# One four-bank ACTIVATE for each unit's exponentials in a four-layer graph network

**Trace summary.** One profiled execution on the slowest core, in us unless ns is written; L12 is line 12 of the kernel. 1 busy time (PEld: TensorE's weight loads), 2 busy tenths in 40 slices (PEclk: granted clock), 3 DMA queues, 4 the chain that ended last, 5 costly groups with the idle time before them and its releaser, 6 DMA issues.

```text
span 301.7 us, 4355 instructions; the slowest of 8 cores (295.7 to 301.7 us)
## 1 busy us (share of the span) xinstructions
PE 240.2 (80%) x1534; PEld 173.8 (58%) x1534; DVE 196.2 (65%) x468; ACT 151.0 (50%) x267; POOL 82.0 (27%) x102
## 2 busy tenths in 40 slices
PE   6687883969879659488897769998959989758994
PEld 6253221223224148377786559996748878547883
DVE  2529995488976964779963497932085442388964
ACT  1145562475865440338784366655521231537894
POOL 3214599353942320500543001421000000000111
PEclk9689798697989978869999778999979999997998
DMA  6983450003220000000000000000000000000011
GB/s 124 282 304 103 144 176 4 0 12 104 97 70 2 0 0 3 0 0 0 2 1 3 0 0 0 2 0 2 0 1 0 2 0 0 0 2 1 5 33 35
DMA packets 4757, 11.43 MB, mean 38 GB/s; under 512 B 384, under 2 KB 2560, under 8 KB 4608
## 3 DMA queue, kind: packets, MB, share of 16 engines
q1 hardware_dynamic: 4736, 11.16, 12.2%
HBM read 10.63 MB, written 0.52 MB: 37 GB/s over the span
## 4 chain that ended last, share of the span: by engine, by line
PE 42%; DVE 18%; issue 15%; POOL 10%; DMA 6%; ACT 6%; SPq 1%; DVEq 0%; POOLq 0%; ACTq 0%
PE psum L635 10%; PE psum L384 9%; DMA later<-in_later 5%; PE psum L366 5%; DVE gat_t L256 4%; DVE gat_y L240 3%; DVE att_wt L997 2%; PE psum L499 2%; PE psum L819 2%; PE psum L861 2%; POOL later L1196 2%; POOL att_recB L1177 2%; POOL att_total L1187 2%; PE psum L838 2%; PE psum L880 2%
## 5 line engine op out<-in xcount | busy, mean ns | idle before, releaser
L997 DVE SCALAR_TENSOR_TENSOR att_wt<-att_wt,clip_high 128x1024 f32<-128x1024 f32 x32 | 47.8, 1532 | 11.3 <-ACT att_wt L912 9.0
L912 ACT ACTIVATE att_wt<-psum 128x1024 f32<-128x1024 f32 x32 | 31.0, 1021 | 29.0 <-PE psum L861 28.9
L366 PE MATMUL psum<-ident,gat_pr 128*128 128x128 f32 x192 | 27.7, 291 | 11.1 <-ACT gat_pr L318 11.0
L384 PE MATMUL psum<-gat_H,gat_prT 128*128 128x128 f32 x256 | 33.2, 285 | 0.1
L635 PE MATMUL psum<-fc_H,clip_high 128*128 128x257 f32 x128 | 30.4, 394 | 3.3 <-DVE clip_high L533 3.3
L122 POOL TENSOR_TENSOR ln_rstd<-ln_var_eps,minus_half 128x1 f32<-128x1 f32 (+2 forms) x22 | 19.4, 882 | 46.9 <-DVE ln_var_eps L109 46.9
L384 PEld LDWEIGHTS psum<-gat_H,gat_prT 128*128 128x128 f32 x256 | 31.6, 201 | 0.5 <-ACT gat_prT L325 0.2
L366 PEld LDWEIGHTS psum<-ident,gat_pr 128*128 128x128 f32 x192 | 22.8, 149 | 13.9 <-ACT gat_pr L318 13.8
L635 PEld LDWEIGHTS psum<-fc_H,clip_high 128*128 128x128 f32 x128 | 25.0, 198 | 7.5 <-issue 3.7
L318 ACT ACTIVATE gat_pr<-gat_t,gat_shift 128x1024 f32<-128x1024 f32 x16 | 18.4, 1148 | 15.1 <-DVE gat_shift L260 9.5
L325 ACT ACTIVATE gat_prT<-psum 128x1024 f32<-128x1024 f32 x24 | 24.3, 1013 | 1.5 <-PE psum L366 1.5
(11 more groups left out here) (148 smaller groups left out, 440.4 us busy)
## 6 DMA issues: line engine op xcount, KB each, us to landing
adj<-in_adjT SPq DMA_DIRECT2D x8, 512.0 KB, 9.2
adj<-in_adj SPq DMA_DIRECT2D x8, 512.0 KB, 3.3
later<-in_later SPq DMA_DIRECT2D x1, 1484.0 KB, 15.9
x<-in_x SPq DMA_DIRECT2D x2, 256.0 KB, 3.9
out_x<-x SPq DMA_DIRECT2D x4, 128.0 KB, 1.8
first<-in_first SPq DMA_DIRECT2D x1, 193.0 KB, 4.8
```

Of the source, the lines that this page charges most:

```text
L366: last = pe.transpose(self.turned(t)[:, j * P:(j + 1) * P], self.m["pr"][:, t % 3, j * P:(j + 1) * P], self.w["ident"])
L384: last = pe.matmul(self.acc(t), self.m["prT"][:, t % 2, j * P:(j + 1) * P], self.H[:, j, 0:F], start=(j == 0), stop=(j == NT - 1))
L912: act.activation(self.wt[:, u % WT_RING, 2 * p:2 * p + 2, :], self.scores[:, 2 * p:2 * p + 2, :], ACT.Exp, scale=SCORE_SCALE).then_inc(sel ...
L997: dve.scalar_tensor_tensor(out=wt, in0=wt, scalar=CLIP_LO, in1=self.clip_high[:, c:c + 1, k * HALF:(k + 1) * HALF].broadcast_to([P, 2, HALF]),
```

**Timings so far.**

- time, median of 3 runs: 301.12 us (300.65 to 302.42)
- the profiled execution: its own time: 303.48 us
- its span on the slowest core, core 0: 301.7 us
- spans of the 8 cores: 295.7 to 301.7 us
- mean granted TensorE clock of the cores: 0.907 to 0.931
- PE busy: 240.2 us (80%)
- DVE busy: 196.2 us (65%)
- ACT busy: 151.0 us (50%)
- POOL busy: 82.0 us (27%)

**Task.**

```python
h = jnp.maximum(_layernorm(x, axis=-1), 0.0)
x = x + _L0_gnn_ref(h, adj, ...)
...
def _L0_gnn_ref(x, adj_matrix, ...):          # N = 1024, H = 4 heads, Dh = 32
    q = (x @ Wq.T + bq).reshape(B, N, H, Dh).transpose(0, 2, 1, 3)   # k and v likewise
    scores = jnp.einsum('bhnd,bhjcd->bhnjc', q, kc) / jnp.sqrt(jnp.asarray(Dh, dtype=q.dtype))
    scores = jnp.clip(scores, -10.0, 10.0)
    scores = jnp.where(mask == 0, jnp.asarray(-10.0, scores.dtype), scores)
    attn = jax.nn.softmax(scores, axis=-1)
    ctx = jnp.einsum('bhnjc,bhjcd->bhnd', attn, vc)
    ...
```

**Modification.** One ACTIVATE over all four banks (128x2048) takes the place of two over two banks each (128x1024). The semaphore `exp_made` now rises once in a unit, and the three places that wait for it count by units. Both clips of a unit stay separate instructions, and both wait for the one ACTIVATE.

```diff
@@ tensor_last_O
         if source == 0:
-            pe.wait_ge(self.exp_made, 2 * UNITS)
+            pe.wait_ge(self.exp_made, UNITS)
@@ tensor_scores
         if u > 0:
-            pe.wait_ge(self.exp_made, 2 * u)
+            pe.wait_ge(self.exp_made, u)
@@ scalar_exp
-        for p in range(2):
-            act.wait_ge(self.qk_done, u + 1)
-            if u >= WT_RING:
-                act.wait_ge(self.pv_done, u - WT_RING + 1)
-            act.activation(self.wt[:, u % WT_RING, 2 * p:2 * p + 2, :], self.scores[:, 2 * p:2 * p + 2, :], ACT.Exp,
-                           scale=SCORE_SCALE).then_inc(self.exp_made, 1)
+        act.wait_ge(self.qk_done, u + 1)
+        if u >= WT_RING:
+            act.wait_ge(self.pv_done, u - WT_RING + 1)
+        act.activation(self.wt[:, u % WT_RING, :, :], self.scores, ACT.Exp, scale=SCORE_SCALE).then_inc(self.exp_made, 1)
@@ vector_clip
-        dve.wait_ge(self.exp_made, 2 * u + p + 1)
+        dve.wait_ge(self.exp_made, u + 1)
```

**Predicted.** The prediction took a chain through TensorE, VectorE, ScalarE and GpSimd, no engine alone, to pace the attention. It summed -0.4 + 0.8 + 0.9 = +1.3 us, from 301.1 to 302.4 us, with 300.4 to 304.4 us in 8 of 10 cases.

**Outcome.** Slower: a run takes 0.95% more time than it did.

The changed kernel takes 304.04 us (median, 303.72 to 304.56), and the one before 301.12 us (300.65 to 302.42) in the runs beside it. A sixth run of the kernel before, 311.62 us, was in a slower state that any kernel falls into at times, and it is left out, as such runs are in all ratios that follow. The ratio is 1.0095 with a 95% interval of 1.0067 to 1.0123, so the change costs 0.95%, about 2.9 us. In the profiled execution the spans of the eight cores are 299.9 to 302.8 us (before: 295.7 to 301.7), and the mean of the eight rose from 298.2 to 301.4 us.

What follows compares the result with a forecast made beforehand.

Steps and rivals of the forecast that it cites:

- four banks at 1.87 us: ScalarE's exponential: one ACTIVATE over four banks estimated at 1.87 us, against 1.94 us for the two together.
- the late start at 0.85 us: VectorE's first clip of a unit: predicted to start about 0.85 us later than before, mostly absorbed by idle time.
- the last unit passes it on: Last unit's chain from exponential to clips and layer norm: about 0.8 us predicted lost there.
- a second place, at 0.9 us: VectorE's product queued behind a clip and feeding GpSimd's sum on the chain: one delay counted, 0.9 us lost.
- -0.4 for the shorter instruction: ScalarE's merged exponential, ahead of the next unit's scores: 0.4 us counted as saved over the kernel.
- the shifted clips were to meet less of GpSimd's work: VectorE's clips: part of the 299.6 us case, where later clips meet less GpSimd work; no separate size given.
- Its case for that side, 299.6 us: Whole kernel: VectorE's delays all absorbed, full saving reaches TensorE's scores, 299.6 us; faster by over 0.5% given chance 0.12.
- the full gain of 1.1 us: TensorE's scores: the saving if all 16 units were bound by waiting for both halves of the exponential, 1.1 us.

**Why the prediction had the direction right and the size wrong.**

**The main cause.** The kernel became 0.95% slower (1.0095, 1.0067 to 1.0123) because VectorE's first clip of a unit can start only when the exponentials of all four banks are made, about 0.85 us later than before. That late start is the cause and not the form of the instruction: with the two ACTIVATEs left as they were and only the first clip made to wait for both, the kernel took 1.014 times the time before (1.0118 to 1.0162). A few units are enough for it: with one ACTIVATE in units 10, 14 and 15 and two in all others the kernel took 1.0096 times the time before (1.0059 to 1.0132), as much as with the change everywhere. The traces show it best at the end of the attention: of the 2.66 us that it grew by, 1.45 us lie in the step to the exponential of unit 15 and 0.86 us behind it (means of the cores).

**What was right.** The prediction put four banks at 1.87 us; the merged ACTIVATE took 1.879. It put the late start at 0.85 us and said that the last unit passes it on to the end of its clips; they ended 4.27 us after the start of the exponential in place of 3.41, which is 0.86 more. It also named VectorE's product (the context times the reciprocals of the sums), queued behind a clip and feeding GpSimd's sum, as a second place, at 0.9 us. The nearest place in the traces is unit 10: the step from the exponential of unit 11 to that of unit 12 grew from 5.12 to 5.85 us (medians) in the changed kernel, and to 6.16 us with one ACTIVATE in unit 10 alone. But that the size fits is partly luck. In the kernels with unit 10 merged and units 11 to 13 not, the delay was gone by unit 14: from the exponential of unit 9 to that of unit 14 they took 26.7 to 26.8 us, and kernels with two ACTIVATEs throughout those units 26.5 to 26.9 us. The changed kernel lost 0.81 us there, so the late clips of the units around it take part, and which of them isn't shown.

**The step that failed: counting one such product and not two.** The sum was -0.4 for the shorter instruction, +0.8 for the last unit and +0.9 for one product, +1.3 us in all, and 2.9 us were measured. What it lacked is unit 14. VectorE's product behind the clips of unit 14 isn't only input of GpSimd's sum: TensorE's output projection (the attention's result times the output weights) stands in its queue ahead of the scores of unit 15 and waits for that product to be made. This wait grew from 0.63 to 2.11 us in the mean of the eight cores, and the step to the exponential of unit 15 from 6.37 to 7.63 us, 1.26 us in the median. It is more than the 0.85 us of the late start, because the clips themselves went from 2.36 to 2.77 us or more on six of the eight cores: a GpSimd copy that had run behind them fell into them. The trace of before already told of the place: the product was the last thing that the projection waited for, 0.34 to 1.06 us long on the eight cores. The prediction had thought of clips and GpSimd only for the good, as the shifted clips were to meet less of GpSimd's work; here they met more. (Its case for that side, 299.6 us, also holds 0.4 us without a row behind it, as 301.1 less the full gain of 1.1 us is 300.0.)

**The other term: the gain, which stays open.** The prediction counted 0.4 us saved. In the first two steps of the attention it shows, 3.14 us in place of 3.20. Over more units it isn't seen: from the exponential of unit 0 to that of unit 9 the changed kernel took 43.1 us (mean of the cores), and eight kernels with two ACTIVATEs in all of these units took 42.7 to 43.5 us, a scatter wider than the gain. The kernel with one ACTIVATE in all units but 10, 14 and 15 took 1.0033 times the time before (1.0005 to 1.0062), but it can't test the gain. Its merged ACTIVATE raised the semaphore by 2 and started about 0.05 us later for it, in unit 13 0.3 us or more. Together these may account for the whole loss. So no run shows the 0.4 us, and none rules it out.

**Do the terms add up?** In the changed kernel they nearly do: in medians 0.73 us in the step to unit 12, 1.26 us in the step to unit 15 and 0.86 us in the last unit make 2.85 us, and the whole attention grew by 2.66 us in the mean. One at a time they don't. With one ACTIVATE in unit 10 alone, in unit 14 alone or in unit 15 alone the ratio was 1.0001, 0.9997 and 1.0004, though each trace shows its delay in place (the step to unit 12 at 6.16 us, that to unit 15 at 7.63 us, the last clip at 4.27 us). In pairs, units 14 and 15 gave 1.0060 (1.0023 to 1.0098) and units 10 and 14 gave 1.0050 (1.0022 to 1.0078). So a single delay of about 1 us is swallowed behind the place where it arises, and where several come together a loss is left.

**What swallows it is only partly known.** The delay of unit 10 is made up within the attention, before the exponential of unit 14, as said. The delay of unit 14 alone stands at the end of the attention in part: from the first exponential to the end of the last clip that kernel took 80.7 us in place of 80.2, and what lies behind the last clip 199.3 us in place of 200.6 (one profile of each, means of the cores). Its mean granted clock of TensorE in the timed runs was 0.929 against 0.921 before. Among the cores of one kernel a clock higher by 0.01 went with a span shorter by about 1.2 us (a line through the cores of the timed runs, each kernel about its own mean). For not quite 0.008 that is an estimate of 0.9 us, about the size of the delay, so the clock can account for this case. It can't for all: with one in units 10 and 14 the clock was 0.929 as well, against 0.924, and the loss was there; with one ACTIVATE in unit 15 alone it was 0.923 against 0.921 and the loss was not. What unit 10 adds may lie in the clock too: five of the eight cores ran at half the clock behind the long wait in the profile with units 10 and 14 merged, and none with unit 14 alone, but that is one profile of each. Nor was it tried to hold the clock fixed. Why the delays don't add stays open.

**What to carry to other kernels.**

A merged instruction saves a little, here 0.06 us, and takes from the next engine the head start on the first part, here 0.85 us. Merge where the consumer is late anyway, or where it is merged too. To price the loss, look behind the delayed instruction in its own engine's queue: whatever stands there (here a product) comes as late, and each other engine that waits for it is a place to count. A test that undoes the change in one place may show nothing, though the place matters; test the suspected places together, and their complement. And give the test the form of the change itself: here a semaphore raised by 2 in place of 1 took the whole saving back.

**What the runs showed of the hardware.**

The clips and GpSimd's work lengthen each other. A pair of clips took 2.36 us with GpSimd idle and 2.81 us on core 6 with the 128x512 copy beside it. The copy took 0.61 us alone, and 0.98 us beside the clips of unit 14 on core 6 of the kernel with that unit alone merged. The Trainium skill, page "SBUF — State Buffer", section "Terms", says that VectorE and GpSimd arbitrate for a shared port pair, which one of them holds for a whole instruction while the other is blocked. By that rule the trace agrees in that the clips lengthen, by 0.45 us for a copy of 0.61 us.

A longer wait of TensorE had two opposite ends. In the changed kernel, cores 3 and 6 both waited over 2 us ahead of the output projection, 2.53 and 2.04 us. Core 3 was granted half the clock behind it, core 6 the full one (the stretch, its length in us, PE busy, granted clock, DMA share, GB/s; core 3 first):

```profile
85.00:91.90 6.90, 4.38 (x36) 0.98 0.00 0
91.90:96.00 4.10, 4.09 (x20) 0.50 0.01 4
```

```profile
93.60:96.00 2.40, 2.38 (x20) 1.00 0.02 7
```

The 0.50 is the 1.2 GHz level and the 1.00 the 2.4 GHz one. On core 3 the projection took 2.08 us in place of 1.16 and the step to unit 15 9.5 us in place of 7.6, so such a wait cost nearly 2 us more on two of the eight cores. The length of the wait doesn't decide it alone: core 0 waited 2.53 us too, and its projection took 1.16 us.

An ACTIVATE that raised a semaphore by 2 started 0.05 us later than one that raised it by 1 where ScalarE had been idle (1.26 against 1.21 us after the first matmul of its scores), and 0.3 us or more later where another ACTIVATE ended just ahead (0.41 to 0.67 us between the two, against 0.11). The runs compare the two only in this kernel and don't say what lies between.
